# Expert loads issued together behind a scatter-add's landing, and slot transposes on fp32r operands

## What was changed

The three loads of an expert are issued in the order up, down, slot rows. The first now waits also for the down weights' low part four experts back and for a new semaphore, which GpSimd raises right before the first scatter-add of an expert (so after the landing of the one before it; by 2 at the first expert): expert n waits for the start of the scatter-adds of expert n - 5, hence for the landing of those of n - 6. The slots get a buffer of their own of type fp32r, and the transposes read it with an fp32r identity.

```diff
--- before.py
+++ after.py
@@ -61,9 +61,10 @@
         db = work[:, 16, :]
         raw = work[:, 0:16, :].rearrange("p (s n) t -> p s (n t)", s=RAW)
 
-        pool = sb("flat_or_gathered", [P, RAW * NS * ROW])
-        fT = pool[:, 0:2 * NC * T].rearrange("p (b c t) -> p b c t", b=2, c=NC)
-        xe = pool[:, :].rearrange("p (s h r) -> p s h r", s=RAW, h=NS)
+        with nc.sbuf_tensor("flat", [P, RAW * NS * ROW], FP) as flats:
+            fT = flats[:, 0:2 * NC * T].rearrange("p (b c t) -> p b c t", b=2, c=NC)
+        slots_in = sb("slot_rows_in", [P, RAW * NS * ROW], FR)
+        xe = slots_in[:, :].rearrange("p (s h r) -> p s h r", s=RAW, h=NS)
 
         parts = [sb(f"parts{n}", [P, 2, NC * T], FR) for n in (0, 1)]
         flat_hi = [x[:, 0, :].rearrange("p (c t) -> p c t", c=NC) for x in parts]
@@ -110,6 +111,7 @@
         tfd = sb("tf_decay", [P, B])
         tfi = sb("tf_scale", [P, B])
         ident = sb("ident", [P, P])
+        ident_r = sb("ident_for_slots", [P, P], FR)
         lower = sb("before", [P, P], F16)
         ones = sb("ones", [P, P], F16)
         iota = sb("iota", [P, E])
@@ -188,6 +190,8 @@
 
         s_go = sem("s_indirect_may_go")
 
+        s_landed = sem("s_results_landed_and_two")
+
         NT = B * NC
         EARLY = len(acc)
         NCH = 8
@@ -316,17 +320,19 @@
             for x in (0, 1):
                 sp.wait_ge(s_sent[x], 16 * NI * K * B // 2)
             for e in range(RAW):
-                sp.dma_start(xe[:, e, :, :], rows[e * CAP:(e + 1) * CAP, :].rearrange("(p h) r -> p h r", h=NS)).then_inc(s_xg[e], 16)
+                sp.dma_start(xe[:, e, :, :].bitcast(FP), rows[e * CAP:(e + 1) * CAP, :].rearrange("(p h) r -> p h r", h=NS)).then_inc(s_xg[e], 16)
+
 
             with sp.Fori(1, E // RAW) as i:
                 for u in range(RAW):
                     sp.wait_ge(s_upl, i * RAW + (u - RAW + 1))
+                    sp.wait_ge(s_dnl, i * RAW + (u - RAW + 1))
+                    sp.wait_ge(s_landed, i * RAW + (u - RAW + 1))
                     sp.dma_start(raw[:, u, 0:UPW], upT[bass.ds(i * RAW + u, 1)].rearrange("o p n -> (o p) n")).then_inc(s_raw[u], 16)
+                    sp.dma_start(raw[:, u, UPW:UPW + DNW], downT[bass.ds(i * RAW + u, 1)].rearrange("o p n -> (o p) n")).then_inc(s_raw[u], 16)
                     sp.wait_ge(s_tr, 2 * (i * RAW + (u - RAW + 1)))
                     sp.wait_ge(s_wx, i * RAW + (u - RAW + 1))
-                    sp.dma_start(xe[:, u, :, :], rows[bass.ds((i * RAW + u) * CAP, CAP), :].rearrange("(p h) r -> p h r", h=NS)).then_inc(s_xg[u], 16)
-                    sp.wait_ge(s_dnl, i * RAW + (u - RAW + 1))
-                    sp.dma_start(raw[:, u, UPW:UPW + DNW], downT[bass.ds(i * RAW + u, 1)].rearrange("o p n -> (o p) n")).then_inc(s_raw[u], 16)
+                    sp.dma_start(xe[:, u, :, :].bitcast(FP), rows[bass.ds((i * RAW + u) * CAP, CAP), :].rearrange("(p h) r -> p h r", h=NS)).then_inc(s_xg[u], 16)
 
 
         @block.tensor
@@ -436,7 +442,7 @@
                     for c in (2 * n, 2 * n + 1):
                         for h in range(NS):
                             o = (c % 2) * CAP + h * P
-                            ins = pe.transpose(tbank[n][:, o:o + P], xe[:, u, h, c * P:(c + 1) * P], ident[:, :])
+                            ins = pe.transpose(tbank[n][:, o:o + P].bitcast(FR), xe[:, u, h, c * P:(c + 1) * P], ident_r[:, :])
                     ins.then_inc(s_tr, 1)
 
             def expert_weights(u, dn):
@@ -986,6 +992,7 @@
             def spare_slots():
 
                 dve.wait_ge(s_count, 1)
+                link(dve.tensor_copy(ident_r[:, :], ident[:, :]))
                 after(tt(spare[:, :].rearrange("p (e h) -> p e h", h=NS), slot[:, None, :].to_broadcast([P, E, NS]),
                          total[:, 0:E][:, :, None].to_broadcast([P, E, NS]), ALU.is_ge))
                 dve.tensor_scalar(sparebits[:, :], spare[:, :], float(2 ** 30), None, ALU.mult).then_inc(s_spare, 1)
@@ -1040,7 +1047,7 @@
                     dve.wait_ge(s_sc[u % 2], (2 * i + (u // 2 - 1)) * 32)
                 if isinstance(e, int) and e == 1:
                     dve.wait_ge(s_acc, NI * B)
-                link(dve.tensor_copy(wx[:, u, :][:, :, None], xe[:, u, :, bass.ds(e + C, 1)]))
+                link(dve.tensor_copy(wx[:, u, :][:, :, None], xe[:, u, :, bass.ds(e + C, 1)].bitcast(FP)))
                 dve.tensor_tensor(token[:, u, :], xe[:, u, :, C + E].bitcast(I32), sparebits[:, bass.ds(e * NS, NS)],
                                   ALU.bitwise_or).then_inc(s_wx, 1)
                 for n in range(2):
@@ -1129,7 +1136,10 @@
                 pl.wait_ge(s_wx, e + 1)
                 for h in range(NS):
                     pl.wait_ge(s_y, 2 * e + h + 1)
-                    pl.sem_inc(s_go, 1)
+                    if h == 0:
+                        pl.sem_inc(s_landed, 2 if e == 0 else 1)
+                    else:
+                        pl.sem_inc(s_go, 1)
                     pl.indirect_dma_start(out[:, :], bass.IndirectOffsetOnAxis(ap=token[:, e % RAW, h:h + 1], axis=0),
                                           yb[:, 2 * x + h, :], None, compute_op=ALU.add,
                                           bounds_check=NTOK - 1, oob_is_err=False).then_inc(s_sc[x], 16)
```

## The computation

```python
x = x + ffn(bi_wkv(x, side, side, w, u, cond))
# ffn, with flat = hidden.reshape(T, D); E = 32, K = 4, CAP = 256, D = 512, H = 256
topk_idx, topk_w = route_tokens(sigmoid(flat @ gate_w.T), bias_corr)
pos = position of each choice within its expert; valid = pos < CAP
xe = zeros((E, CAP, D)).at[e_flat, pos].set(flat[tok], mode='drop')
h = relu2(einsum('ecd,ehd->ech', xe, up_w))
ye = einsum('ech,edh->ecd', h, down_w)
routed = sum over K of where(valid, ye[e_flat, pos], 0) * topk_w
shared = relu2(hidden @ shared_up_w.T) @ shared_down_w.T
return routed + shared
```

## Baseline

| what | value |
| --- | --- |
| time, median of 3 (lowest to highest) | 567.28 us (566.89 to 568.4) |
| profiled execution, its own time | 566.01 us |
| its span | 564.3 us |
| TensorE busy, whole span | 437.7 us (78%) |
| GpSimd scatter-adds (L1133), 64 | 102.1 us busy, 147.5 us idle before them |
| first scatter-add of the first and of the last expert starts | 321.39 and 553.09 us |
| share of the chain that ended last: landings of `out_rows<-y,slot_token` | 21% |
| slot transposes (L439), 256 | 37.2 us busy, mean 283 ns |
| loads of one expert, KB, issue to landing | slot rows 560, 5.5 us; up 512, 5.1 us; down 512, 3.3 us |

### Its profile

One profiled execution on the slowest core, in us unless ns is written; L12 is line 12 of the kernel. 1 busy time (PEld: TensorE's weight loads), 2 busy tenths in 40 slices (PEclk: granted clock), 3 DMA queues, 4 the chain that ended last, 5 costly groups with the idle time before them and its releaser, 6 DMA issues. The chain is left out here.

```text
span 564.3 us, 7864 instructions
## 1 busy us (share of the span) xinstructions
PE 437.7 (78%) x2365; PEld 362.4 (64%) x2365; DVE 401.0 (71%) x737; ACT 346.7 (61%) x528; POOL 196.4 (35%) x160
## 2 busy tenths in 40 slices
PE   0043793867799797989999998989798999989920
PEld 0022572645577565867887887979787989878810
DVE  5899689998899969984504666777566578656600
ACT  5655483765567584554444776878575888767610
POOL 1000000048501852056573134444434345434442
PEclk9997796997979898999999999999898999998975
DMA  7899763536611225017507987677687677783143
GB/s 245 333 341 403 302 258 154 222 117 205 121 40 38 83 61 75 2 45 287 77 14 234 318 263 238 230 240 234 209 251 226 213 245 254 260 234 44 12 62 50
DMA packets 41691, 102.04 MB, mean 181 GB/s; under 512 B 13541, under 2 KB 13669, under 8 KB 41600
## 3 DMA queue, kind: packets, MB, share of 16 engines
q1 hardware_dynamic: 20144, 68.96, 35.5%
q0 software_dynamic: 16640, 14.33, 13.9%
q10 hardware_dynamic: 4880, 18.43, 8.2%
HBM read 69.03 MB, written 61.87 MB: 232 GB/s over the span
## 5 line engine op out<-in xcount | busy, mean ns | idle before, releaser
L1133 POOL DMA_INDIRECT out_rows<-y,slot_token x64 | 102.1, 1595 | 147.5 <-ACT y L693 92.2
L1109 POOL DMA_INDIRECT slot_rows<-token_rows,slot_of_choice x64 | 76.3, 1193 | 88.1 <-issue 58.7
L336 PE MATMUL bank<-shared_down,h_hi 128*128 128x512 f32 x128 | 55.0, 429 | 21.4 <-DVE h_lo L864 19.6
L693 ACT ACTIVATE y<-bank,slot_weight 128x512 f32<-128x512 f32 x64 | 42.8, 687 | 42.5 <-DMA out_rows<-y,slot_token 24.1
L336 PE MATMUL bank<-parts,shared_up 128*128 128x512 f32 x128 | 53.4, 417 | 2.8 <-ACT token_rows L635 2.1
L1018 DVE TENSOR_TENSOR parts<-work,parts 128x1024 fp32r<-128x1024 f32 x32 | 39.1, 1223 | 21.4 <-ACT parts L654 21.2
L337 PE MATMUL bank<-shared_down,h_hi 128*128 128x512 f32 x128 | 53.0, 414 | 0.0
L338 PE MATMUL bank<-shared_down,h_lo 128*128 128x512 f32 x128 | 52.8, 413 | 0.0
L337 PE MATMUL bank<-parts,shared_up 128*128 128x512 f32 x128 | 52.0, 407 | 0.0
L338 PE MATMUL bank<-parts,shared_up 128*128 128x512 f32 x128 | 51.7, 404 | 0.0
L439 PE MATMUL bank<-ident,flat_or_gathered 128*128 128x128 f32 x256 | 37.2, 283 | 17.2 <-DVE h_hi L1048 10.0
(11 more groups left out here) (154 smaller groups left out, 1259.8 us busy)
## 6 DMA issues: line engine op xcount, KB each, us to landing
slot_rows<-zeros ACTq DMA_DIRECT2D x7, 2560.0 KB, 13.3
flat_or_gathered<-slot_rows SPq DMA_DIRECT2D x32, 560.0 KB, 5.5
work<-upT SPq DMA_DIRECT2D x32, 512.0 KB, 5.1
work<-downT SPq DMA_DIRECT2D x32, 512.0 KB, 3.3
work<-kT SPq DMA_DIRECT2D x16, 256.0 KB, 4.2
work<-xT SPq DMA_DIRECT2D x16, 256.0 KB, 3.6
out_rows<-y POOLq DMA_DIRECT2D x16, 256.0 KB, 6.9
y<-sdownT SPq DMA_DIRECT2D x4, 512.0 KB, 8.3
```

The source lines that it names most:

```text
L336: pe.matmul(dst, lhs[0], rhs[0], start=first, stop=False)
L693: act.activation(yb[:, 2 * (u % 2) + h, :], ybank[h][:, :], ACT.Copy, scale=wx[:, u, h:h + 1]).then_inc(s_y, 1)
L1109: pl.indirect_dma_start(rows[:, :], bass.IndirectOffsetOnAxis(ap=place_of[:, b, i * K + k:i * K + k + 1], axis=0), rowt[:, x, i, :], None, ...
L1133: pl.indirect_dma_start(out[:, :], bass.IndirectOffsetOnAxis(ap=token[:, e % RAW, h:h + 1], axis=0), yb[:, 2 * x + h, :], None, compute_op ...
```

## Forecast, written ahead of the run

The prediction took the serial chain of scatter-adds as the bound: 8.3 us per expert in place of 7.47, over 26 experts plus 22 us, less 2 us for the transposes, plus 20 us. It forecast 587 us, range 558 to 603.

## Measured

Change in run time: +5.0%.

| | before | after |
| --- | --- | --- |
| time, median | 567.15 us (566.89 to 568.4) | 594.46 us (592.95 to 595.61) |
| ratio to before, 95% interval | | 1.0499 [1.0467, 1.0531] |
| span of the profiled execution | 564.3 us | 593.5 us |
| first scatter-add of the first and of the last expert starts | 321.39 and 553.09 us | 318.58 and 582.08 us |
| mean distance of experts 0 to 27 (start of the last less start of the first, by 27) | 7.48 us | 8.63 us |

Experts are counted from 0. A pair is the two scatter-adds of one expert; its landing is counted from the issue of the second, and its distance is the time from its start to the start of the next pair. Landings and distances are those of one profiled execution of each kernel.

A forecast was written before the change was run, and what follows sets the result against it.

The forecast's parts named there:

- The serial chain of scatter-adds sets the pace; TensorE fills the rest.: Expert stretch: two scatter-adds per expert wait for the previous landing, 7.47 us apart; TensorE needs about 6.7 us, then waits.
- predicted gain of 2 us: Slot transposes on TensorE: being faster gives back perhaps 2 us in all, at the start and the end.
- 4.20 us for one expert and 6.17 us for the next, with the loads ahead of the first pair and behind the start of the second.: Landings before the change: 4.20 us with down load 1.18 us ahead of first scatter-add, 6.17 us with it 0.27 us after.
- All loads go out at the first scatter-add, never ahead, in the very stretch in which the scatter-adds' descriptors arrive; this makes the landings longer.: DMA after the change: an expert's three loads, 1,584 KB, always meet its scatter-adds; 8.3 us per expert in place of 7.47.
- 0.8 + 1.2 + 4.1 + 1.2 + 1.0 = 8.3 us per expert, over 26 experts.: Per expert after the change: idle, issue to first bytes, loads, scatter-add traffic, landing; 8.3 us in place of 7.47.
- the 4.1 us of loads: Term of the per-expert sum: three loads bring 1,584 KB at 397 GB/s, about 4.1 us.
- The 1.2 us of scatter-add traffic: Term of the per-expert sum: the scatter-adds' own DMA traffic after the loads, 1.2 us.
- the three other terms, 3.0 us together: Terms of the per-expert sum: 0.8 us idle, 1.2 us from issue to first bytes, 1.0 us to the landing.
- The other side: Scatter-add chain: landings average 4.0 us, an expert takes 6.7 us, kernel about 545 us; faster by over 0.3% had 0.24.

## Afterwards

### Why the prediction was right, and which term was too small

**Main cause.** The wait that ties an expert's loads to the start of a pair of scatter-adds puts all 1,584 KB of them on the DMA engines beside every pair, and the chain of scatter-adds, where each pair waits for the landing of the one before, sets the pace of the experts (each expert has a pair; its landing is counted from the issue of the second of the two). With that one wait taken out of the changed kernel it took 560.85 us in place of 594.46. The mean distance between experts (start of one pair of scatter-adds to the next) was 7.48 us before, 8.63 us with the tie and 7.44 us without it. With the tie each burst of loads leaves 0.3 us behind the landing of a pair, and the next pair lands 0.2 to 1.5 us after the last load of the burst, so the DMA engines run empty around each landing: they were unused for 2.92 us per expert, against 2.19 us before and 2.0 us with the wait taken out. That is 0.73 of the 1.15 us. The loads' engine time makes up most of the rest, 4.93 in place of 4.46 us per expert, since they can no longer run ahead.

**"The serial chain of scatter-adds sets the pace; TensorE fills the rest."** Right. The fp32r transposes, with the loads left as before, gave 565.67 us, ratio 1.0 [0.9966, 1.0034], although a transpose's median fell from 273 to 250 ns. The predicted gain of 2 us from them can be neither seen nor ruled out: the interval is as wide.

**"4.20 us for one expert and 6.17 us for the next, with the loads ahead of the first pair and behind the start of the second."** These two pairs did not show that the place of the loads makes the difference. In the changed kernel the loads go out at the same place beside both, and they land after 4.64 and 6.17 us: three quarters of the difference of 1.97 us stays with the pairs themselves. Why is open; they move 0.00 and 0.02 MB.

**"All loads go out at the first scatter-add, never ahead, in the very stretch in which the scatter-adds' descriptors arrive; this makes the landings longer."** Right, but for the exact place: the first load goes out 0.6 us ahead of the first scatter-add, 0.3 us after the landing before. With the loads' part of the change alone the kernel took 590.81 us, ratio 1.0446 [1.0388, 1.0505]. With the tie kept and the two weight loads cut to a quarter of their bytes it took 547.26 us: it is through the bytes that the wait makes the landings long. With the loads tied to a pair one expert earlier, so that they had much longer to arrive, the time stayed at 590.1 us; a late arrival at the engines that use them is a few microseconds at most. With the loads 0.6 us later against the pair, the time was 608.33 us, 0.57 us more per expert.

**"0.8 + 1.2 + 4.1 + 1.2 + 1.0 = 8.3 us per expert, over 26 experts."** The mechanism held, and the sum was too small: 8.63 us over 27 distances. The term that was too small is the 4.1 us of loads (1,584 KB at 397 GB/s). Their packets took 57.1% of the DMA engines' time in this stretch, 4.93 us per expert, or 4.75 us for each of the 28 bursts in it, at 341 GB/s. The 1.2 us of scatter-add traffic was too large (9.0%, 0.78 us), and the three other terms, 3.0 us together, measured 2.92 us. Two errors partly cancelled, so that the sum came this close is in part luck.

The scatter-add traffic isn't one number either. A pair that moves almost nothing lands with the loads, 7.1 us after the first load's issue (403.46 to 410.53 us, 421.59 to 428.72 us; with the loads 0.6 us later 410.60 to 417.71 us), so that most such experts take about 7.4 us. The pair of 411.41 us between them moves 0.52 MB, 2.98 us of engine time on top of the loads, and its expert took 10.7 us. Before, 14 of the 27 distances were under 7 us; after, one. Of the 31.0 us, 22.5 us are from these 14 (17.5 us of it from raising them to 7.4 us; expert 10, counted from 0, went from 5.4 to 7.4 us). Another 5.6 us are from experts 25 and 26, which before had no loads beside them, as the last went out at 503.52 us and the pair of expert 25 at 508.38 us; now the last goes out at 542.01 us. The other 11 lost 2.9 us together (expert 11 went from 10.3 to 10.7 us). More than half of the rise of the mean is a floor under the quick experts.

**The other side: "loads no longer meet a landing from behind, 545 us".** It did not come. The prediction gave a faster kernel a chance of 0.24; it would have needed landings of 4.0 us after the second issue, and the changed kernel's chain has 4.64, 8.00, 4.73 and 7.83 us in a row. What the prediction didn't see is that sending the three loads together, without the tie, is a small gain: 560.85 us, ratio 0.9908 [0.9879, 0.9937]. Which part of that comes from the order up, down, slot rows, and which from holding the first load back until the down buffer is free, was not tried. The fp32r transposes were in that kernel as well; alone they gave nothing measurable.

The Trainium skill, "DMA: Bandwidth & Descriptors", section "Issuing engines are not separate DMA queues", says that transfers issued by SyncE, ScalarE or GpSimd run on the same 16 DMA engines and interleave. The runs agree: loads issued by SyncE lengthened scatter-adds issued by GpSimd, the median time from issue to landing from 4.5 to 6.0 us.

### What to carry to other kernels

Where a serial chain goes through DMA landings, ask for every bulk load what it shares the DMA engines with. A wait that starts the loads at a link of the chain lines them up with it every time, and the DMA engines stand empty until the link before has landed; without it the loads drift into the gaps, and here half of the links stayed short. Judge by the distribution of the links, not by their mean: a floor under the short links cannot be seen in the long ones, which catch the eye. A load that is needed a whole stage later was here best released by its own buffer alone (560.85 us, against 594.46 and 590.1 us with the tie to one pair or to the one before).

### What the runs showed of the hardware

- A pair of scatter-adds that moves almost nothing (0.00 MB) did not land before the 1,584 KB of loads that were issued with it, but with them: 7.07, 7.13 and 7.11 us after the first load's issue in three places of two kernels. Where the loads' packets had all started within 0.8 us of the second issue (413.26 us, and 0 GB/s from 414 us on, in the kernel without the tie), the landing came 2.73 us after it; with no loads at all, at the end of the kernel before, 3.02 us.
- Pairs of the same shape (256 rows of 2 KB) differ much, and by the bytes that they really move: at the end of the kernel before, without any loads, the landing took 3.02 us at 0.00 MB, 4.06 us at 0.14 MB, and 5.24, 5.18 and 4.95 us at 0.52 MB. The three full pairs kept the DMA engines busy for about 4 us each (49.7% of 7.91 us for the one of 545.17 us).
- A semaphore that GpSimd raises "before the second" of two scatter-adds had been raised when the first one had just started: the load that waits for it was issued 0.04 us after that start and 1.8 us before the second.
- After TensorE had stood idle from about 418.6 to 422.6 us in the changed kernel, its granted clock was at full speed until about 423.7 us, then 0.50 (1.2 GHz) until about 427 us, and then 1.00 (2.4 GHz) again.
